# Attention's column factors applied behind the transpose, and a feed-forward that works channel-major

## The chip, the cores and the metric

One core of a Trainium2 chip runs the whole kernel. The metric is the device time of one execution in microseconds; each time given is a median of several executions. The engines are PE (matrix products and transposes), ACT (activations and copies), DVE (vector operations), POOL (vector operations in SBUF only) and SP (here: DMA issue).

## The reference

The input x is 8 batches of 64 x 16 tokens with 128 channels, in fp32. Three layers follow one another.

```python
# layer 0, attention: 8 heads, each with all 128 channels
scores = einsum('bhlfc,bhmgc->bhlfmg', q, k) / sqrt(c)
a = softmax(scores, axis=4)      # over m (64 positions)
a = softmax(a, axis=5)           # over g (16 features)
z = einsum('bhlfmg,bhmgc->bhlfc', a, v) ...
x1 = layer_norm(x + out_proj(z)); x2 = layer_norm(x1 + relu(x1 @ w1.T + b1) @ w2.T + b2)
# layer 1: two scans over the sequence (forward, backward) on a normalised x2
# layer 2: softmax gate over 64 experts, top 8, two-layer experts; result added to the residual
```

Two softmaxes stand one behind the other: the first is normalised over m for each g (16 row sums of 64), the second over g for each m (64 column sums of 16).

## The kernel before, in words

The program runs stage after stage: `setup`, `attention`, `feed_forward`, `scans`, `route`, `experts`. Each stage is a block in which every engine has its own list of instructions; semaphores order them. The order on each engine is written by hand.

**Attention** (lines 173 to 533). The query-key product of a head is written as x_q times a folded weight `w_score` times x_k. A tile is 128 queries by 1024 keys of one head; the keys are ordered g-major, so a tile is 16 groups of 64. There are 8 batches x 2 halves x 8 heads = 128 units of 4 tiles, 512 tiles. All engines walk over a step number n; each function takes the tile that its lag gives it.

- PE at step n: `score(n)` (two products of 512 columns, L292), now and then `prepare` (transposes of the next batch, L270) and `ask` (the unit's q product, L281), `weigh` (two of eight products of the transposed tile with x_tok, L303), `join` (L312), `end`, and `turn(n-6)` (eight transposes of the finished tile, in two halves of four, L327).
- ACT at step n: `turn_copy(n-7)` (two 128x512 copies from PSUM into a_t, L376), `u_copy` (L383), `second(n-3)` (exponential over 1024, L418), `far(n-1)` (eight exponentials of 64 out of PSUM, six of them with a row sum, L406), `ask_copy` (L367), `near(n-1)` (exponential over the other 512, L413).
- DVE at step n: `top(n-1)` (negated maxima, L484), `row_sums(n-2)` (ten of 16 groups, L512), `column_inverse(n-5)` (L507), `row_inverse(n-2)` (L519), `shift(n-1)` (L493), `column_sums(n-4)` (64 sums of 16 over 1024 elements, L501).
- POOL at step n: `rows(n-2)` (times the row inverses, L453), `columns(n-5)` (times the column inverses, L458), and at a batch half's end `add` (L464).

What leaves PE through the double buffer `ps_t` (2 x 512 columns: the prepares, asks, ends and both halves of each turn) goes by a list of fills: fill i waits until fill i-2 has been emptied by ACT (`place`, L259). The scores have a double buffer `ps_s` of their own; score(t) waits for the far exponentials and the shift of tile t-2. Eight tiles s are kept in SBUF.

**Feed-forward** (lines 560 to 849). 16 groups of 4 x 128 tokens go through a pipeline of depth 7. x is loaded again and added to acc (L841); three layer norms are token-major: statistics on DVE (L790, L797), the power -0.5 on POOL for the three norms at once (12 elements, L759), the normalisation on DVE (L805), gains and biases on POOL (128x512 each, five in a group: L763, L767, L769, L773, L777). PE transposes z, makes the hidden layer (8 passes, L688), the second product as 4 x 4 groups of 128x128 token-major (L694), transposes u and makes dt (L680). The weights are loaded at the stage's beginning, after attention has ended. A loop holds four steps.

## Time and profile before

| | us |
|---|---|
| median of 3 runs | 3898.36 (3898.2 to 3901.86) |
| the profiled execution: its time | 3901.18 |
| the profiled execution: its span | 3899.5 |
| PE busy | 3639.3 (93%) |
| DVE busy | 3259.5 (84%) |
| ACT busy | 3259.0 (84%) |
| POOL busy | 2924.3 (75%) |

The span is the time from the first to the last instruction of the profiled execution; busy times are shares of it. Records of ACT's instructions overlap, as the next one starts while the last one drains: the distance between two starts tells what an instruction costs, its own length how long its result takes. "x4" merges four instructions of one kind that follow each other; the length is then that of all four. PE's fp32 products of 512 columns are recorded as two passes each.

### The profile page before, as it was taken

How to read it: one execution, taken by the hardware profiler on the slowest of the kernel's cores; microseconds unless marked ns; L12 is line 12 of the kernel's file. 1: busy time of each engine (PE TensorE's matmuls, PEld its weight loads, DVE VectorE, ACT ScalarE, POOL GpSimd, SP SyncE). 2: the span in 40 equal slices, each digit the busy share in tenths (PEclk: the TensorE clock that was granted, in tenths of full speed). 3: DMA queues.
4: the chain of work that ended last, by engine and by line, in shares of the span. 5: the costliest groups of instructions: out<-in, count | busy, mean ns of one | idle time of the engine just before them, and what ended most of it. 6: DMA issues, size and time to landing. Idle time of an engine off the chain costs nothing. (4 is left out here: it accounts for less than half of the span.)

```text
span 3899.5 us, 58069 instructions
## 1 busy us (share of the span) xinstructions
PE 3639.3 (93%) x15228; PEld 2138.7 (55%) x15228; DVE 3259.5 (84%) x5059; ACT 3259.0 (84%) x11218; POOL 2924.3 (75%) x2076
## 2 busy tenths in 40 slices
PE   7999999999999999999999999996776999999877
PEld 4555555555555555555555555543554777777555
DVE  5999999999999999999999999993866777776531
ACT  6999999999999999999999999992224777777531
POOL 4888888888888888888888888884652888888600
PEclk8999999999999999999999999998886999999768
DMA  1000000000000000000000000001101211121316
GB/s 44 1 1 1 12 1 1 12 1 1 12 1 1 1 12 1 1 12 1 1 12 1 1 1 1 1 1 41 36 27 37 56 57 58 55 59 58 109 65 244
DMA packets 84852, 100.85 MB, mean 26 GB/s; under 512 B 10424, under 2 KB 46716, under 8 KB 84540
## 3 DMA queue, kind: packets, MB, share of 16 engines
q1 hardware_dynamic: 83228, 95.99, 8.1%
q8 instruction: 121, 1.98, 0.2%
q14 instruction: 191, 1.56, 0.1%
q10 hardware_dynamic: 1312, 1.31, 0.1%
HBM read 84.17 MB, written 4.72 MB: 23 GB/s over the span
## 5 line engine op out<-in xcount | busy, mean ns | idle before, releaser
L406 ACT ACTIVATE a_s<-a_ps_s,a_minus_top 128x64 f32<-128x64 f32 x4096 | 1288.7, 651 | 5.7 <-DVE a_minus_top L484 5.6
L453 POOL TENSOR_TENSOR a_s<-a_s,a_row_inv 128x1024 f32<-128x1024 f32 x512 | 974.8, 1904 | 417.8 <-DVE a_row_inv L519 416.3
L458 POOL TENSOR_TENSOR a_s<-a_s,a_col_inv 128x1024 f32<-128x1024 f32 x512 | 1213.1, 2370 | 0.0
L406 ACT ACTIVATION_READ_ACCUMULATOR a_s<-a_ps_s,a_minus_top 128x1 f32 x3072 | 1029.6, 553 | 0.0
L292 PE MATMUL a_ps_s<-a_x_k,a_q_t 128*128 128x512 f32 x2048 | 994.7, 608 | 35.2 <-ACT a_s L406 7.7
L501 DVE TENSOR_REDUCE a_col_sum<-a_s 128x64 f32<-128x1024 f32 x512 | 994.5, 1942 | 0.0
L303 PE MATMUL a_ps_u<-a_a_t,x_tok 128*128 128x512 f32 x2048 | 964.1, 593 | 2.8 <-ACT a_u_t L383 2.8
L376 ACT ACTIVATE a_a_t<-a_ps_t 128x512 f32<-128x512 f32 x1024 | 722.3, 913 | 20.9 <-PE a_ps_t L36 20.8
L418 ACT ACTIVATE a_s<-a_s 128x1024 f32<-128x1024 f32 x512 | 700.1, 1367 | 0.4 <-POOL a_s L453 0.4
L36 PEld LDWEIGHTS a_ps_t<-ident,a_s 128*128 128x128 f32 x4096 | 475.4, 141 | 321.4 <-issue 260.6
L303 PEld LDWEIGHTS a_ps_u<-a_a_t,x_tok 128*128 128x128 f32 x2048 | 387.3, 190 | 480.6 <-issue 476.5
L484 DVE TENSOR_REDUCE a_minus_top<-a_ps_s 128x16 f32<-128x1024 f32 x512 | 622.1, 1215 | 11.9 <-PE a_ps_s L292 11.9
L36 PE MATMUL a_ps_t<-ident,a_s 128*128 128x128 f32 x4096 | 556.9, 275 | 27.5 <-ACT a_z_rows L396 16.5
L413 ACT ACTIVATE a_s<-a_s,a_q_bk 128x512 f32<-128x512 f32 x512 | 556.2, 1086 | 0.0
L292 PEld LDWEIGHTS a_ps_s<-a_x_k,a_q_t 128*128 128x128 f32 x2048 | 349.5, 190 | 339.5 <-issue 251.3
L512 DVE TENSOR_REDUCE a_row_sum<-a_s 128x10 f32<-128x640 f32 x512 | 416.0, 812 | 90.6 <-ACT a_s L413 90.6
L493 DVE SCALAR_TENSOR_TENSOR a_s<-a_ps_s,a_q_bk,a_minus_top 128x512 f32<-128x512 f32 x512 | 334.3, 653 | 0.1
L1252 DVE SCALAR_TENSOR_TENSOR m_half<-m_ps,m_cw,m_half 128x512 f32<-128x512 f32 x288 | 215.3, 748 | 111.1 <-ACT m_half L1112 107.3
L507 DVE RECIPROCAL a_col_inv<-a_col_sum 128x64 f32<-128x64 f32 x512 | 278.0, 543 | 0.3 <-POOL a_s L458 0.3
L1112 ACT ACTIVATE m_half<-m_ps,m_cb,m_cw 128x512 f32<-128x512 f32 x96 | 74.6, 778 | 143.9 <-PE m_ps L1010 118.8
L1161 ACT ACTIVATE m_reach<-m_reach,m_total 128x128 f32<-128x128 f32 x512 | 162.0, 389 | 5.1 <-DMA m_reach<-sums 5.1
L1223 POOL TENSOR_TENSOR m_weight<-m_decay,m_bc 128x512 f32<-128x512 f32 x128 | 163.1, 1274 | 0.0
(240 smaller groups left out, 4709.1 us busy)
## 6 DMA issues: line engine op xcount, KB each, us to landing
m_reach<-sums SPq DMA_DIRECT2D x128, 256.0 KB, 3.2
ring_w<-in_L_ffn_weight SPq DMA_DIRECT2D x128, 256.0 KB, 6.9
x_in<-in_x SPq DMA_DIRECT2D x8, 512.0 KB, 4.5
x_tok<-in_x SPq DMA_DIRECT2D x16, 256.0 KB, 5.6
f_x<-in_x SPq DMA_DIRECT2D x16, 256.0 KB, 2.8
u_t_all<-f_u_t SPq DMA_DIRECT2D x16, 256.0 KB, 2.3
m_c_t<-m_bc_t SPq DMA_DIRECT2D x32, 128.0 KB, 2.3
out<-e_out SPq DMA_DIRECT2D x16, 256.0 KB, 2.3
```

What stands on the lines that cost most here:

```text
L36: return nc.tensor.transpose(out, in_, ident)
L292: last = nc.tensor.matmul(ps_s[:, t % 2, half * 512:half * 512 + 512], q_t[:, u % 2, j * P:(j + 1) * P], x_k[:, b % 2, half * 512:half * 5 ...
L303: last = nc.tensor.matmul(ps_u[:], x_tok[:, b % 2, i, :], a_t[:, u % 2, i, :], start=(i == 0), stop=(i == TILES - 1))
L376: nc.scalar.activation(a_t[:, u % 2, 4 * half:4 * half + 4, j * P:(j + 1) * P], ps_t[:, i % 2, :].rearrange("p (i q) -> p i q", q=P), ACT. ...
L406: last = nc.scalar.activation(s[:, t % RING, g * L:(g + 1) * L], ps_s[:, t % 2, g * L:(g + 1) * L], ACT.Exp, bias=minus_top[:, t % 2, g:g ...
L413: nc.scalar.activation(s[:, t % RING, 0:NEAR * L], s[:, t % RING, 0:NEAR * L], ACT.Exp, bias=q_bk[:, b % 2, UNIT * part + t % UNIT, h:h + ...
L418: nc.scalar.activation(s[:, t % RING], s[:, t % RING], ACT.Exp).then_inc(exp2, 1)
L453: pool.tensor_tensor(view, view, row_inv[:, t % 2, :, None].to_broadcast([P, F, L]), ALU.mult).then_inc(scaled1, 1)
L458: pool.tensor_tensor(view, view, col_inv[:, t % 2, None, :].to_broadcast([P, F, L]), ALU.mult).then_inc(scaled2, 1)
L484: nc.vector.tensor_reduce(minus_top[:, t % 2], ps_s[:, t % 2].rearrange("p (g m) -> p g m", g=F), AX.X, ALU.max, negate=True).then_inc(max ...
L501: nc.vector.tensor_reduce(col_sum[:, t % 2], s[:, t % RING].rearrange("p (g m) -> p m g", g=F), AX.X, ALU.add).then_inc(col_summed, 1)
L512: nc.vector.tensor_reduce(row_sum[:, t % 2, 0:DVE_SUMS], s[:, t % RING].rearrange("p (g m) -> p g m", g=F)[:, 0:DVE_SUMS, :], AX.X, ALU.ad ...
```

## The change

In attention the tile is no longer multiplied by the column inverses before it is transposed. Instead:

- POOL adds the tile's two halves, and the halves of that (`tree(n-4)`: 512 and 256 elements), and DVE's column sums go over the 256 that are left.
- DVE makes the inverses at step n for tile n-4; PE transposes these 128x64 (`flip(n-5)`) into ps_t, as a fill of the same list; ACT copies the 64x128 result twice, to partitions 0 to 63 and 64 to 127 of `c_t` (`flip_copy(n-5)`, between far and near).
- PE turns tile n-5 in the same step (before: n-6), and DVE empties each half out of ps_t by a multiplication with c_t into a_t (`scale(n-6, half)`), where ACT made a copy.
- All eight far exponentials have a row sum on ACT, and DVE sums the eight near groups (before: ten).
- POOL adds x and the bias row to acc once a batch (`base_rows`), and `add` adds z to that.

SP loads the weights of feed-forward and scans behind the last batch of attention. Feed-forward is written out for all groups (no loop): x is not loaded again; the normalisation is an ACT activation with scale and bias (shift = -mean x rstd, made on POOL); the first norm's gain and bias are applied by ACT as it copies the transposed z; the second product is channel-major (four products of 512 columns), DVE adds bias and z in one operation, PE transposes back; u is copied straight into u_t; POOL takes each norm's power alone (4 elements).

```diff
+                if 0 <= n - 5 < N:
+                    add("flip", n - 5)
+                    add("turn", n - 5, 0)
+                    add("turn", n - 5, 1)
...
+                    sp.wait_ge(based, b - 1)
                 load_batch(sp, d, k, b)
+            load_ffn_weights(sp, d, k["fw"])
+            load_scan_weights(sp, d, k["mw"])
...
-                if i >= 2:
-                    pe.wait_ge(emptied, i - 1)
+                if i >= 2 and kinds[i - 2][0] == "turn":
+                    pe.wait_ge(scaled2, nth[kinds[i - 2]])
+                elif i >= 2:
+                    pe.wait_ge(emptied, nth[kinds[i - 2]])
                 return ps_t[:, i % 2, :]
...
+            def flip(t):
+                out = place(fill["flip", t])
+                pe.wait_ge(col_inverted, t + 1)
+                transpose(nc, out[0:L, 0:P], col_inv[:, t % 2, :], k["ident"][:]).then_inc(filled, 1)
             def turn(t):
-                pe.wait_ge(scaled2, t + 1)
+                pe.wait_ge(exp2, t + 1)
...
-                if 0 <= n - 6 < N:
-                    turn(n - 6)
+                if 0 <= n - 5 < N:
+                    flip(n - 5)
+                    turn(n - 5)
...
-            def turn_copy(t):
-                u, j = t // UNIT, t % UNIT
-                for half in range(2):
-                    i = fill["turn", t, half]
-                    act.wait_ge(filled, i + 1)
-                    if j == 0 and half == 0 and u >= 2:
-                        act.wait_ge(weighted, u - 1)
-                    nc.scalar.activation(a_t[:, u % 2, 4 * half:4 * half + 4, j * P:(j + 1) * P], ps_t[:, i % 2, :].rearrange("p (i q) -> p i q", q=P),
-                                         ACT.Copy).then_inc(emptied, 1)
...
+            def flip_copy(t):
+                i = fill["flip", t]
+                act.wait_ge(filled, i + 1)
+                if t >= 2:
+                    act.wait_ge(scaled2, 2 * (t - 1))
+                nc.scalar.activation(c_t[0:L, t % 2, :], ps_t[0:L, i % 2, 0:P], ACT.Copy)
+                nc.scalar.activation(c_t[L:P, t % 2, :], ps_t[0:L, i % 2, 0:P], ACT.Copy).then_inc(emptied, 1)
...
-                    total = {} if g < DVE_SUMS else {"accum_out": row_sum[:, t % 2, g:g + 1]}
                     last = nc.scalar.activation(s[:, t % RING, g * L:(g + 1) * L], ps_s[:, t % 2, g * L:(g + 1) * L], ACT.Exp,
-                                                bias=minus_top[:, t % 2, g:g + 1], **total)
+                                                bias=minus_top[:, t % 2, g:g + 1], accum_out=row_sum[:, t % 2, g:g + 1])
...
+            def base_rows(b):
+                pool.wait_ge(k["batch_loaded"][b % 2], 48 * (b // 2 + 1))
+                pool.tensor_tensor(k["acc"][:, b * TILES:(b + 1) * TILES, :], k["x_in"][:, b % 2], k["bias_row"][:, None, :].to_broadcast([P, TILES, C]),
+                                   ALU.add).then_inc(based, 1)
...
-            def columns(t):
-                pool.wait_ge(col_inverted, t + 1)
-                view = s[:, t % RING].rearrange("p (g m) -> p g m", g=F)
-                pool.tensor_tensor(view, view, col_inv[:, t % 2, None, :].to_broadcast([P, F, L]), ALU.mult).then_inc(scaled2, 1)
+            def tree(t):
+                pool.wait_ge(exp2, t + 1)
+                if t >= 1:
+                    pool.wait_ge(quartered, t)
+                pool.tensor_tensor(half_sum[:], s[:, t % RING, 0:T // 2], s[:, t % RING, T // 2:T], ALU.add).then_inc(halved, 1)
+                pool.wait_ge(halved, t + 1)
+                if t >= 2:
+                    pool.wait_ge(col_summed, t - 1)
+                pool.tensor_tensor(part_sum[:, t % 2], half_sum[:, 0:T // 4], half_sum[:, T // 4:T // 2], ALU.add).then_inc(quartered, 1)
             def add(u):
                 b, part, h = unit(u)
-                pool.wait_ge(emptied, fill["end", u] + 1)
+                pool.wait_ge(emptied, nth["end", u])
+                pool.wait_ge(based, b + 1)
                 out = k["acc"][:, b * TILES + UNIT * part:b * TILES + UNIT * part + UNIT, :]
-                pool.tensor_tensor(out, z_rows[:], k["bias_row"][:, None, :].to_broadcast([P, UNIT, C]), ALU.add).then_inc(added, 1)
+                pool.tensor_tensor(out, out, z_rows[:], ALU.add).then_inc(added, 1)
...
+                if 0 <= n - 4 < N:
+                    tree(n - 4)
                 if 0 <= n - 2 < N:
                     rows(n - 2)
-                if 0 <= n - 5 < N:
-                    columns(n - 5)
...
-                dve.wait_ge(exp2, t + 1)
-                nc.vector.tensor_reduce(col_sum[:, t % 2], s[:, t % RING].rearrange("p (g m) -> p m g", g=F), AX.X, ALU.add).then_inc(col_summed, 1)
+                dve.wait_ge(quartered, t + 1)
+                nc.vector.tensor_reduce(col_sum[:, t % 2], part_sum[:, t % 2].rearrange("p (g m) -> p m g", m=L), AX.X, ALU.add).then_inc(col_summed, 1)
             def column_inverse(t):
                 dve.wait_ge(col_summed, t + 1)
                 if t >= 2:
-                    dve.wait_ge(scaled2, t - 1)
-                nc.vector.reciprocal(col_inv[:, t % 2], col_sum[:, t % 2]).then_inc(col_inverted, 1)
+                    dve.wait_ge(filled, fill["flip", t - 2] + 1)
+                nc.vector.reciprocal(col_inv[:, t % 2, :], col_sum[:, t % 2]).then_inc(col_inverted, 1)
+            def scale(t, half):
+                u, j = t // UNIT, t % UNIT
+                i = fill["turn", t, half]
+                dve.wait_ge(filled, i + 1)
+                if half == 0:
+                    dve.wait_ge(emptied, nth["flip", t])
+                if j == 0 and half == 0 and u >= 2:
+                    dve.wait_ge(weighted, u - 1)
+                nc.vector.tensor_tensor(a_t[:, u % 2, 4 * half:4 * half + 4, j * P:(j + 1) * P], ps_t[:, i % 2, :].rearrange("p (i q) -> p i q", q=P),
+                                        c_t[:, t % 2, None, :].to_broadcast([P, 4, P]), ALU.mult).then_inc(scaled2, 1)
...
+                if 0 <= n - 6 < N:
+                    scale(n - 6, 0)
                 if 0 <= n - 2 < N:
                     row_sums(n - 2)
-                if 0 <= n - 5 < N:
-                    column_inverse(n - 5)
+                if 0 <= n - 6 < N:
+                    scale(n - 6, 1)
                 if 0 <= n - 2 < N:
                     row_inverse(n - 2)
+                if 0 <= n - 4 < N:
+                    column_sums(n - 4)
                 if 0 <= n - 1 < N:
                     shift(n - 1)
                 if 0 <= n - 4 < N:
-                    column_sums(n - 4)
+                    column_inverse(n - 4)
...
+            def hidden(i):
+                pe.wait_ge(z_copied, i + 1)
+                for j in range(FC):
+                    if FC * i + j >= 2:
+                        pe.wait_ge(h_copied, FC * i + j - 1)
+                    nc.tensor.matmul(ps_h[:, j % 2, :], w1_t[:, j, :], z_t[:, i % 2, :], start=True, stop=True).then_inc(h_made, 1)
+            def back(i):
+                if i >= 1:
+                    pe.wait_ge(t_added, i)
+                for j in range(FC):
+                    pe.wait_ge(h_copied, FC * i + j + 1)
+                    last = nc.tensor.matmul(ps_y[:], w2_t[:, j, :], h_t[:, j, :], start=(j == 0), stop=(j == FC - 1))
+                last.then_inc(y_made, 1)
...
+            steps((hidden, 0), (turn_t, 1), (turn_z, -1), (back, 0), (turn_u, 2), (steps_of, 3))
...
+            def normalize(m, i, out, src):
+                act.wait_ge(ready[m], i + 1)
+                for j in range(GROUP):
+                    last = nc.scalar.activation(out[:, j, :], src[:, j, :], ACT.Identity, bias=shift[:, m, i % 2, j:j + 1], scale=rstd[:, m, i % 2, j:j + 1])
+                last.then_inc(unit[m], 1)
...
+            def z_copy(i):
+                act.wait_ge(z_turned, i + 1)
+                if i >= 2:
+                    act.wait_ge(t_added, i - 1)
+                nc.scalar.activation(z_t[:, i % 2, :], ps_z[:], ACT.Identity, bias=cols[:, BE1:BE1 + 1], scale=cols[:, G1:G1 + 1]).then_inc(z_copied, 1)
...
+            steps((relu, 0), (unit_u, 2), (z_copy, -1), (unit_z, -2), (unit_t, 1), (u_copy, 2))
...
+            def root(m):
+                def part(i):
+                    q = i % 2
+                    pool.wait_ge(averaged[m], i + 1)
+                    if i >= 2:
+                        pool.wait_ge(unit[m], i - 1)
+                    pool.tensor_tensor(rstd[:, m, q], mean_var[:, m, q, :, 1], eps[:], ALU.add).then_inc(eps_added[m], 1)
+                    pool.tensor_tensor(shift[:, m, q], mean_var[:, m, q, :, 0], minus[:], ALU.mult).then_inc(turned_sign[m], 1)
+                    pool.wait_ge(eps_added[m], i + 1)
+                    pool.tensor_tensor(rstd[:, m, q], rstd[:, m, q], power[:], ALU.pow).then_inc(rooted[m], 1)
+                    pool.wait_ge(rooted[m], i + 1)
+                    pool.wait_ge(turned_sign[m], i + 1)
+                    pool.tensor_tensor(shift[:, m, q], shift[:, m, q], rstd[:, m, q], ALU.mult).then_inc(ready[m], 1)
+                return part
+            def gain(i):
+                pool.wait_ge(unit[LN2], i + 1)
+                pool.tensor_tensor(t[:, i % 2], t[:, i % 2], w["rows"][:, 0, None, :].to_broadcast([P, GROUP, C]), ALU.mult).then_inc(gained, 1)
+                pool.wait_ge(gained, i + 1)
+                pool.tensor_tensor(acc(i), t[:, i % 2], w["rows"][:, 1, None, :].to_broadcast([P, GROUP, C]), ALU.add).then_inc(kept, 1)
+            steps((root(LN3), 2), (root(LN1), -2), (root(LN2), 1), (gain, 1))
...
+            def add_back(i):
+                dve.wait_ge(y_made, i + 1)
+                if i >= 2:
+                    dve.wait_ge(t_turned, i - 1)
+                nc.vector.scalar_tensor_tensor(out=y_t[:, i % 2, :], in0=ps_y[:], scalar=cols[:, B2:B2 + 1], in1=z_t[:, i % 2, :],
+                                               op0=ALU.add, op1=ALU.add).then_inc(t_added, 1)
...
+            steps((add_back, 1), (see_kept, 2), (see_rows, -2), (see_t, 1), (add_dt, 4 - 1))
...
```

## Rows read from the trace of the kernel before

**Rows 1.** Stretch of attention: busy us (count) of PE, PEld, DVE, ACT, POOL; granted PE clock.

```profile
1000.00:2000.00 1000.00, 980.91 (x3478) 515.22 (x3476) 964.22 (x1184) 995.15 (x3682) 842.78 (x405) 1.00 0.02 4
```

**Rows 2.** Timeline of PE in attention; columns: start us, length us, engine, line, operation.

```profile
1521.58 1.02 PE L281 MATMUL a_ps_t<-a_x_q,w_score 128*128 128x512 f32 x2
1522.43 1.88 PE L303 MATMUL a_ps_u<-a_a_t,x_tok 128*128 128x512 f32 x4
...
1525.01 1.18 PE L36 MATMUL a_ps_t<-ident,a_s 128*128 128x128 f32 x8
1526.03 1.88 PE L292 MATMUL a_ps_s<-a_x_k,a_q_t 128*128 128x512 f32 x4
...
1530.34 1.91 PE L292 MATMUL a_ps_s<-a_x_k,a_q_t 128*128 128x512 f32 x4
...
1541.51 1.02 PE L281 MATMUL a_ps_t<-a_x_q,w_score 128*128 128x512 f32 x2
```

**Rows 3.** Timeline of ACT over one tile.

```profile
1531.37 1.36 ACT L418 ACTIVATE a_s<-a_s 128x1024 f32<-128x1024 f32 x1
1532.32 1.02 ACT L406 ACTIVATE a_s<-a_ps_s,a_minus_top 128x64 f32<-128x64 f32 x3
1532.91 0.53 ACT L406 ACTIVATION_READ_ACCUMULATOR a_s<-a_ps_s,a_minus_top 128x1 f32 x1
...
1534.45 1.08 ACT L413 ACTIVATE a_s<-a_s,a_q_bk 128x512 f32<-128x512 f32 x1
1535.06 1.44 ACT L376 ACTIVATE a_a_t<-a_ps_t 128x512 f32<-128x512 f32 x2
1536.02 1.43 ACT L418 ACTIVATE a_s<-a_s 128x1024 f32<-128x1024 f32 x1
```

**Rows 4.** Timeline of DVE over one tile.

```profile
1532.28 0.65 DVE L493 SCALAR_TENSOR_TENSOR a_s<-a_ps_s,a_q_bk,a_minus_top 128x512 f32<-128x512 f32 x1
1532.85 1.96 DVE L501 TENSOR_REDUCE a_col_sum<-a_s 128x64 f32<-128x1024 f32 x1
1534.72 1.22 DVE L484 TENSOR_REDUCE a_minus_top<-a_ps_s 128x16 f32<-128x1024 f32 x1
1535.86 0.81 DVE L512 TENSOR_REDUCE a_row_sum<-a_s 128x10 f32<-128x640 f32 x1
1536.58 0.54 DVE L507 RECIPROCAL a_col_inv<-a_col_sum 128x64 f32<-128x64 f32 x1
...
1537.15 0.65 DVE L493 SCALAR_TENSOR_TENSOR a_s<-a_ps_s,a_q_bk,a_minus_top 128x512 f32<-128x512 f32 x1
```

**Rows 5.** Groups by line from the later stages; after the bar busy us, mean ns.

```profile
L1223 POOL TENSOR_TENSOR m_weight<-m_decay,m_bc 128x512 f32<-128x512 f32 x128 | 163.1, 1274 | 0.0
...
L1503 POOL TENSOR_TENSOR r_rstd<-r_rstd,r_power 128x4 f32<-128x4 f32 x16 | 16.3, 1020 | 1.2
...
L1679 ACT ACTIVATE e_y_quad<-e_ps_y 128x128 f32<-128x128 f32 x16 | 4.4, 278 | 34.9 <-PE e_ps_y L1641 34.9
```

**Rows 6.** Timeline of attention's drain.

```profile
2629.24 9.32 POOL L458 TENSOR_TENSOR a_s<-a_s,a_col_inv 128x1024 f32<-128x1024 f32 x4
...
2654.80 0.60 ACT L389 ACTIVATE a_z_t<-a_ps_z 128x512 f32<-128x512 f32 x1 [1.22 <-PE a_ps_z L312]
...
2655.45 0.65 PE L36 MATMUL a_ps_t<-ident,a_z_t 128*128 128x128 f32 x4 [0.69 <-ACT a_z_t L389]
2656.14 0.60 ACT L396 ACTIVATE a_z_rows<-a_ps_t 128x512 f32<-128x512 f32 x1 [0.74 <-PE a_ps_t L36]
```

**Rows 7.** The same view over feed-forward.

```profile
2658.00:2928.00 270.00, 188.27 (x906) 126.96 (x907) 174.53 (x674) 71.99 (x116) 156.71 (x132) 0.80 0.12 38
```

**Rows 8.** Timeline of feed-forward: one group apart on POOL, and statistics on DVE.

```profile
2770.12 0.21 POOL L757 TENSOR_TENSOR f_rstd<-f_mean_var,f_eps 128x12 f32<-128x12 f32 x1 [2.82 <-DVE f_mean_var L797]
...
2778.97 0.86 DVE L790 BATCH_NORM_STATS2 f_stats<-f_t 128x6 f32<-128x128 f32 x4
...
2784.24 0.21 POOL L757 TENSOR_TENSOR f_rstd<-f_mean_var,f_eps 128x12 f32<-128x12 f32 x1 [2.81 <-DVE f_mean_var L797]
```

More of the change, by code:

```diff
@@ L644, in _, with steps @@
+        def steps(*parts):
+            for n in range(-2, GROUPS + 4):
+                for part, lag in parts:
+                    if 0 <= n - lag < GROUPS:
+                        part(n - lag)
         @block.tensor
         def _(pe):
[L646 to L652 removed]
@@ L696, in _ @@
-            steps(pe, step)
+            pe.wait_ge(w["loaded"], 16 * w["loads"])
+            for i, (src, out) in enumerate(((w["w1"], ps_h[:, 0]), (w["w2"], ps_h[:, 1]))):
+                for j in range(FC):
+                    last = transpose(nc, out[:, j * P:(j + 1) * P], src[:, j, :], k["ident"][:])
+                last.then_inc(w_turned, 1)
+            transpose(nc, ps_y[:, 0:FC + 3], w["vec"][:], k["ident"][0:FC + 3, 0:FC + 3]).then_inc(w_turned, 1)
+            pe.wait_ge(w_copied, 3)
```

412 lines of the change are left out of this document (154 added, 258 removed).

## The prediction

> **What bounds the kernel now.** I read the busy shares by stage first. Attention takes about two thirds of the span. In a thousand microseconds of it ACT is busy 995 us, PE 981, DVE 964 and POOL 843, at full granted clock [rows 1]. Three engines within a few per cent of each other mean that no one of them can be relieved for long: the next one stands right behind it. So I priced one tile (one 128 x 1024 score block; there are 512, and four of them make a unit) on each engine, from the timelines.
>
> On **PE** a tile without extras goes from score to score in 4.31 us [rows 2]. Two transforms of it (score and weigh) are four passes of 128x512 each, 0.43 us a pass (six passes, weigh and join, take 22.43 to 25.01), so 1.72 each, and the eight transposes take the remaining 0.87, or 0.108 each. A unit adds an ask and a join, 0.86 each. A unit of pure PE work is therefore 4 x 4.31 + 1.72 = 18.96 us. The units in fact come 19.93 us apart (the asks at 1521.58 and 1541.51) [rows 2]: PE stands 0.97 us in each unit, 0.24 us a tile, and this is all that a relief of the other engines can win in the steady part.
>
> On **ACT** the tile beginning at 1531.37 takes 4.65 us without a gap: second exponential 0.95, eight far exponentials 2.13, near exponential 0.61, two turn copies 0.96 [rows 3]. On **DVE** the tile beginning at 1532.28 takes 4.87: shift 0.57, column sums 1.87, maximum 1.14, row sums 0.72, the two reciprocals 0.57 [rows 4]. These are the stalls that PE sees.
>
> **The change, ACT.** The two turn copies go (-0.96). Two more exponentials get a row sum: without one the 64-wide exponential is (32.91 - 32.32) / 3 = 0.20, with one the six of them take 34.45 - 32.91 = 1.54 less a first start, some 0.29 each [rows 3], so +0.2. Two copies of 64 partitions x 128 come in. The nearest row is a 128x128 copy out of PSUM, 278 ns from start to end [rows 5]. A second one starts behind the first after something between 0.20 (64 wide) and 0.48 (512 wide, half of 0.96) [rows 3]; I take 0.19, as a plain copy has no row sum to wait for. The pair costs 0.4 of issue and 0.47 to its end. ACT's tile becomes 4.65 - 0.96 + 0.2 + 0.4 = 4.3.
>
> **DVE.** Column sums over 1024 elements (1.87) become sums over 256, a quarter of the slope plus a start, 0.5. Row sums go over 512 instead of 640, 0.59. Two multiplications 128x512 with an input in PSUM are added; the shift has this form, 0.57 each. The tile becomes 4.87 - 1.37 - 0.13 + 1.14 = 4.5.
>
> **POOL.** A multiplication of 1024 elements goes and two additions of 512 and 256 come: 1.27 by the row of that width [rows 5] and half of it. POOL spent 843 us on some 197 tiles (1184 DVE instructions, six to a tile), 4.28 each [rows 1], and now does less. The once-a-batch base rows and the sum onto acc are covered by the same slack, about 0.5 us a tile; without it they would cost 2.5 us x 8 = 20. The SP queue gets two weight loads behind the last batch load and nothing waits behind them; the loads of x a second time fall away.
>
> **PE, which decides.** It gets one more transpose, the flip of the column factors, 0.108, and with it a **round trip inside the step**. The two buffers of ps_t are now filled in the order flip, first half, second half. The second half takes the flip's buffer and so waits until ACT has made both copies, and that is waited for by everything behind it on PE: the rest of the turn, then the next score. Count from the flip's start. The flip's result is there after 0.28: four transposes after a stop are seen for 0.65 [rows 6], less three starts of 0.108 and some restart. From a result on PE to ACT's start are 0.04 us (2655.45 + 0.65 to 2656.14), from ACT's end to PE's start 0.05 (2654.80 + 0.60 to 2655.45) [rows 6]. ACT needs 0.47. A second semaphore that ACT looks at, and PE's restart, I put at 0.05 together. Sum 0.28 + 0.04 + 0.47 + 0.05 + 0.05 = 0.89. PE has only the flip and the first half to do meanwhile, 0.108 + 0.43 = 0.54. The stall is 0.35 us a tile. It holds if ACT is ready when the flip comes: its work from the copies to the next flip (4.3, and 4.8 with the unit's own copy) fits in PE's tile of 4.77, as does DVE's 4.5, though that with little to spare.
>
> A unit is then 18.96 + 4 x (0.108 + 0.35) = 20.79 us against 19.93: **+0.86 x 128 units = +110 us**. PE takes over ACT's place as the bound. Bounds of the stall: 0.2, if the pair of copies ends after 0.32, and 0.46, if the two run one after the other without overlap, 0.56. That is +33 and +166 us. Even without any stall the flips alone would fill 0.43 of the 0.97 us that PE stands in a unit.
>
> At its end attention gets shorter. Four column multiplications in a row stand on POOL for 9.3 us in the drain [rows 6]; now only the last tile's key sums and inverse stand there. I take -12 us, between -5 and -18. The turnovers of the batches I take at nothing: the same fills, one more wait.
>
> The page that prices this step speaks against the change. The Trainium skill, ScalarE: Activation LUTs, section Rules for kernel authors, budgets about 0.3 us for each ACTIVATE plus 0.83 ns an element. The slope agrees with this trace (278 ns at 128 columns, about 600 at 512), the fixed part does not: it would be 0.17 here. By this page of the Trainium skill two copies end after up to 0.81 us, the stall is 0.69 and attention loses 284 us.
>
> **Feed-forward.** It is 270 us for 16 groups, PE busy 188 us of it at a granted clock of 0.80 [rows 7]. Groups come 14.1 us apart (2770.12 to 2784.24) [rows 8]; 16 of them are 226, and the other 44 us are its start, with the loads of weights and first rows, and its drain. The change loads the weights under attention, keeps x in acc, and moves normalisation from DVE to ACT and takes three of five 128x512 POOL operations away. POOL now does three roots a group of 4 elements: the power takes 1.02 [rows 5], three small ones 0.25 each (0.21 and a gap [rows 8]), so 1.8 a root. What closes the loop is its order: kept(i-2) to its statistics on DVE 1.25 (0.86 and the aggregates [rows 8]), root 1.8, the other two roots 3.6, four normalising ACTIVATEs 1.2, two additions on POOL 2.6, hand-offs 0.3: 10.8 us. PE has 16 passes, 12 transposes and 8 small products, 9.1 us at full clock, 11.4 at a clock of 0.80. I take 11.3. Then 4 us of weight turning, 20 of filling, 15 x 11.3 = 170, and 8 of drain make 202: **-68 us**. Bounds: -85 (10.2 a group), and -27 if groups stay 14.1 apart (4 + 20 + 15 x 14.1 + 8 = 243).
>
> **Sum.** +110 - 12 - 68 = +30 us. The profiled execution has a span of 3899.5 and a time of 3901.2, which is 2.8 above the median of 3898.4; I add to the median: **3928 us**, 0.8% slower.
>
> **The rivals.** First, *the round trip is short* (the other side). If ACT's pair ends early, the stall shrinks. Attention breaks even at a stall of 0.14, and the whole kernel, with -80 us from elsewhere, at 0.29; that is 0.06 us under my sum. At 0.2 the time is 3898 + 33 - 80 = 3851. For it: the sum has three terms without a row of their own. Against it: the flip and the start-up latencies have rows. Chance 0.28.
>
> Second, *the copies run one behind the other, or DVE's tile becomes the bound*. At a stall of 0.46 the time is 3898 + 166 - 80 = 3984. For it: DVE has only 0.25 us to spare, waits for the near exponential (which now stands behind the flip copies on ACT), and each 0.1 us a tile is 51 us. Chance 0.12.
>
> Third, *the copies stand behind a backlog in ACT*. ACT's records in the steady part last longer than their work: a pair of 512-wide copies 1.44 us for starts 0.48 apart [rows 3], where a single one takes 0.60 [rows 6], so some 0.36 of backlog. If that is still there when the flip comes, the stall is 0.35 + 0.36 = 0.71, which is 3898 + 4 x 0.36 x 128 + 30 = 4112. Against it: ACT will have waited for the flip, and a wait empties it. Chance 0.03. The rule of the Trainium skill quoted above (ScalarE: Activation LUTs) would give about this time, by another road.
>
> Fourth, *feed-forward does not speed up*, because PE's clock falls or the loop is longer: groups stay at 14.1 us and only the start is saved, 3898 + 98 - 27 = 3969. For it: the lower clock in this stage [rows 7], and a low clock stretches 16 passes. Against it: PE gets denser. Chance 0.08.
>
> Between them lies the forecast, 3880 to 3960, with 0.49.
>
> **How the numbers follow.** Measurement can tell about 0.2% from no change, 8 us. The first rival gives nearly all of faster, 0.28. The forecast's lower edge, where stall and feed-forward cancel, gives 0.10 of no change. The rest is slower, 0.62. The forecast's own range is 3880 to 3960; the overall one reaches to the first and the second rival: 3850 to 3990.
>
> **What would show it.** In the profile after, steady units stand some 20.8 us apart; PE's second half of the turn waits for c_t's copies in every tile; ACT and DVE are seen waiting, ACT for PE's flip; POOL is under 80%. Feed-forward is near 200 us, POOL its busiest engine, the normalising DVE rows are gone. I am wrong if PE's wait for c_t is under 0.25 us, if DVE shows no gaps in attention, or if groups stay 14 us apart.

## The result, and the profile after

The kernel after takes **3973.68 us** (median; 3967.85 to 3975.08) against 3898.32 in the same comparison: ratio 1.0188, 95% interval 1.0171 to 1.0206, so 75 us slower. The forecast was 3928, 30 us slower. The sign, and where it comes from, came out as argued; two terms of the sum were too kind (ACT's part of the round trip, and the drain), and the feed-forward got its forecast time in another way than the text said. The profiled execution has a span of 3973.4 us and a time of 3975.07.

By stage, from the first to the last record of each (last score tile and attention's end taken apart), the two profiled executions differ so:

| stretch | before, us | after, us | difference | forecast |
|---|---|---|---|---|
| first score to last score | 2580.3 | 2721.8 | +141.5 | +110 |
| drain of attention | 41.7 | 38.7 | -3.0 | -12 |
| attention's end to the start of the scans | 269.5 | 201.7 | -67.8 | -68 |
| scans, route, experts | | | +2.9 | 0 |
| sum | | | +73.6 | +30 |

The two spans differ by 73.9; the 0.3 that are left lie ahead of the first score.

First the stretch of attention that was read before, busy us and counts of PE, PEld, DVE, ACT, POOL, then the granted PE clock:

```profile
1000.00:2000.00 1000.00, 960.79 (x3480) 497.65 (x3481) 884.62 (x1494) 914.39 (x3852) 734.92 (x573) 1.00 0.02 4
```

Beside [rows 1] every engine is busy for less of the same thousand microseconds: PE 981 to 961, DVE 964 to 885, ACT 995 to 914, POOL 843 to 735. Work was taken from three engines, and time was lost all the same: now all of them wait for a chain through two of them. The PE timeline of one tile, the shape of [rows 2]:

```profile
1530.72 1.88 PE L313 MATMUL a_ps_u<-a_a_t,x_tok 128*128 128x512 f32 x4
1532.44 0.27 PE L36 MATMUL a_ps_t<-ident,a_col_inv 128*64 128x128 f32 x1
1532.55 0.60 PE L36 MATMUL a_ps_t<-ident,a_s 128*128 128x128 f32 x4
1533.35 0.66 PE L36 MATMUL a_ps_t<-ident,a_s 128*128 128x128 f32 x4 [0.20 <-ACT a_c_t L391]
1533.85 1.88 PE L302 MATMUL a_ps_s<-a_x_k,a_q_t 128*128 128x512 f32 x4
```

The flip starts at 1532.44 (the transpose out of a_col_inv), the first half of the turn follows, and then PE stands until 1533.35: the bracket says 0.20 us of idle time, released by ACT's L391, the second of the copies into c_t. The 0.20 is what is left after the modelled ends of the matmuls; counted from starts, the second half would have gone at 1532.55 + 0.43 = 1532.98 and went 0.37 later, and its four transposes then take 0.50 to the next score instead of 0.43. That is the whole stall, 0.44 us by these starts; from score to score ordinary tiles stand 4.84 us apart, which is 4.31 + 0.108 + 0.42, and a unit takes 3 x 4.84 + 6.56 = 21.08 us. ACT on the same stretch:

```profile
1532.75 0.27 ACT L390 ACTIVATE a_c_t<-a_ps_t 64x128 f32<-64x128 f32 x1 [0.24 <-PE a_ps_t L36]
1533.03 0.27 ACT L391 ACTIVATE a_c_t<-a_ps_t 64x128 f32<-64x128 f32 x1
1533.33 0.72 ACT L426 ACTIVATE a_s<-a_s,a_q_bk 128x512 f32<-128x512 f32 x1
```

DVE goes on 0.09 us behind the end of the pair:

```profile
1533.39 0.69 DVE L543 TENSOR_TENSOR a_a_t<-a_ps_t,a_c_t 128x512 f32<-128x512 f32 x1
1534.08 0.69 DVE L549 TENSOR_REDUCE a_row_sum<-a_s 128x8 f32<-128x512 f32 x1
```

ACT waits for the flip (its result can be read 0.31 us after the flip's start), makes the first copy at 1532.75 and starts the second only 0.28 later; the second ends at 1533.30 and PE starts 0.05 behind it. So the round trip is 0.31 + 0.28 + 0.27 + 0.05 = 0.91 us, of which PE can fill 0.54. In [rows 3] ACT had no gap; here it stands 0.24 us before the first copy, so it is no backlog that makes the copies late. The groups by line say the same over the whole span (behind the bar busy us, mean ns, then the idle time ahead of the group and what ended most of it):

```profile
L471 POOL TENSOR_TENSOR a_s<-a_s,a_row_inv 128x1024 f32<-128x1024 f32 x512 | 973.4, 1901 | 667.9 <-DVE a_row_inv L556 667.9
...
L543 DVE TENSOR_TENSOR a_a_t<-a_ps_t,a_c_t 128x512 f32<-128x512 f32 x1024 | 702.4, 686 | 298.3 <-ACT a_c_t L391 240.5
...
L36 PE MATMUL a_ps_t<-ident,a_s 128*128 128x128 f32 x4096 | 641.8, 280 | 113.8 <-ACT a_c_t L391 102.5
L36 PEld LDWEIGHTS a_ps_t<-ident,a_s 128*128 128x128 f32 x4096 | 453.1, 141 | 398.9 <-ACT a_c_t L391 220.8
...
L390 ACT ACTIVATE a_c_t<-a_ps_t 64x128 f32<-64x128 f32 x512 | 138.2, 270 | 213.0 <-PE a_ps_t L36 213.0
```

DVE's multiplications, PE's turn and its weight loads all end their idle time on a_c_t, and ACT's first copy ends its own (213.0 us) on PE. POOL, whose work was cut most, now stands 667.9 us for a row inverse that comes with each tile: nothing is late because of it.

Feed-forward, over 202 us from its start, and 80 us of its even part alone:

```profile
2788.00:2990.00 202.00, 163.59 (x580) 84.53 (x578) 70.62 (x462) 134.18 (x289) 112.69 (x229) 0.93 0.00 1
2850.00:2930.00 80.00, 69.92 (x266) 36.64 (x266) 33.07 (x222) 58.99 (x128) 50.25 (x102) 1.00 0.00 1
```

The stage is as short as forecast, but **PE** is its busiest engine (164 of 202 us), ACT the second with 134, and POOL, named for this place, the third with 113. One group, all engines, cut to the chain that closes it:

```profile
2872.44 0.88 DVE L811 BATCH_NORM_STATS2 f_stats<-acc 128x6 f32<-128x128 f32 x4 [3.92 <-POOL acc L797]
...
2873.81 0.20 POOL L784 TENSOR_TENSOR f_rstd<-f_mean_var,f_eps 128x4 f32<-128x4 f32 x1 [1.41 <-DVE f_mean_var L816]
...
2874.11 1.02 POOL L787 TENSOR_TENSOR f_rstd<-f_rstd,f_power 128x4 f32<-128x4 f32 x1
...
2875.50 1.65 ACT L731 ACTIVATE f_u<-acc,f_shift,f_rstd 128x128 f32<-128x128 f32 x4 [1.96 <-POOL f_shift L790]
...
2877.05 0.76 ACT L753 ACTIVATE f_z_t<-f_ps_z,f_cols 128x512 f32<-128x512 f32 x1
...
2877.71 1.64 ACT L731 ACTIVATE f_z<-acc,f_shift,f_rstd 128x128 f32<-128x128 f32 x4
2878.28 0.20 POOL L790 TENSOR_TENSOR f_shift<-f_shift,f_rstd 128x4 f32<-128x4 f32 x1
...
2879.25 1.48 ACT L731 ACTIVATE f_t<-f_ps_t,f_shift,f_rstd 128x128 f32<-128x128 f32 x4
...
2880.81 1.26 POOL L795 TENSOR_TENSOR f_t<-f_t,fw_rows 128x512 f32<-128x512 f32 x1 [2.33 <-ACT f_t L731]
...
2882.15 1.27 POOL L797 TENSOR_TENSOR acc<-f_t,fw_rows 128x512 f32<-128x512 f32 x1
...
2883.45 0.68 DVE L811 BATCH_NORM_STATS2 f_stats<-acc 128x6 f32<-128x128 f32 x3 [3.91 <-POOL acc L797]
```

From one group's statistics to the next one's are 11.01 us (2872.44 to 2883.45), 10.8 in the forecast's loop. But the middle of the loop is another: behind the first root ACT does third normalisation, z copy, first and second normalisation without a gap, 2875.50 to 2880.73. The second and third root lie beside that row and are over at 2878.48, 0.77 us before ACT asks for the last of them at 2879.25. The prediction put the roots one behind the other into the loop (3.6 us) and only four of the ACTIVATEs (1.2).

### The profile page after: what moved, and what is told of

Read it like the earlier page. It is cut to its first block and busy times, and to the rows that moved or that the text cites. A ratio compares the mean times of both kernels' runs of the same rounds, so it can differ in the third digit from the quotient of the medians.

```text
span 3973.4 us, 63319 instructions
## 1 busy us (share of the span) xinstructions
PE 3698.7 (93%) x15420; PEld 2125.4 (53%) x15420; DVE 3081.9 (78%) x5875; ACT 3241.7 (82%) x12418; POOL 2707.7 (68%) x2698
## 5 line engine op out<-in xcount | busy, mean ns | idle before, releaser
L471 POOL TENSOR_TENSOR a_s<-a_s,a_row_inv 128x1024 f32<-128x1024 f32 x512 | 973.4, 1901 | 667.9 <-DVE a_row_inv L556 667.9
L543 DVE TENSOR_TENSOR a_a_t<-a_ps_t,a_c_t 128x512 f32<-128x512 f32 x1024 | 702.4, 686 | 298.3 <-ACT a_c_t L391 240.5
L419 ACT ACTIVATION_READ_ACCUMULATOR a_s<-a_ps_s,a_minus_top 128x1 f32 x4096 | 878.8, 215 | 0.0
L36 PE MATMUL a_ps_t<-ident,a_s 128*128 128x128 f32 x4096 | 641.8, 280 | 113.8 <-ACT a_c_t L391 102.5
L477 POOL TENSOR_TENSOR a_half_sum<-a_s 128x512 f32<-128x512 f32 x512 | 650.5, 1270 | 0.4 <-POOL a_part_sum L481 0.4
L431 ACT ACTIVATE a_s<-a_s 128x1024 f32<-128x1024 f32 x512 | 533.5, 1042 | 0.5 <-POOL a_s L471 0.5
L481 POOL TENSOR_TENSOR a_part_sum<-a_half_sum 128x256 f32<-128x256 f32 x512 | 373.4, 729 | 40.2
L426 ACT ACTIVATE a_s<-a_s,a_q_bk 128x512 f32<-128x512 f32 x512 | 369.9, 723 | 12.9
L549 DVE TENSOR_REDUCE a_row_sum<-a_s 128x8 f32<-128x512 f32 x512 | 350.8, 685 | 3.4 <-ACT a_s L426 3.3
L390 ACT ACTIVATE a_c_t<-a_ps_t 64x128 f32<-64x128 f32 x512 | 138.2, 270 | 213.0 <-PE a_ps_t L36 213.0
L527 DVE TENSOR_REDUCE a_col_sum<-a_part_sum 128x64 f32<-128x256 f32 x512 | 262.1, 512 | 10.5 <-POOL a_part_sum L481 10.3
```

The source lines that it names most:

```text
L36: return nc.tensor.transpose(out, in_, ident)
L419: last = nc.scalar.activation(s[:, t % RING, g * L:(g + 1) * L], ps_s[:, t % 2, g * L:(g + 1) * L], ACT.Exp, bias=minus_top[:, t % 2, g:g ...
L426: nc.scalar.activation(s[:, t % RING, 0:NEAR * L], s[:, t % RING, 0:NEAR * L], ACT.Exp, bias=q_bk[:, b % 2, UNIT * part + t % UNIT, h:h + ...
L431: nc.scalar.activation(s[:, t % RING], s[:, t % RING], ACT.Exp).then_inc(exp2, 1)
L471: pool.tensor_tensor(view, view, row_inv[:, t % 2, :, None].to_broadcast([P, F, L]), ALU.mult).then_inc(scaled1, 1)
L477: pool.tensor_tensor(half_sum[:], s[:, t % RING, 0:T // 2], s[:, t % RING, T // 2:T], ALU.add).then_inc(halved, 1)
```

## The experiments

Theory: attention loses 4 x 128 times what the round trip PE, ACT, ACT, PE exceeds the work that PE has between the flip and the second half of the turn; the feed-forward saves its own share, and the two add up. Rivals: the loss comes from the added work on ACT or DVE; the second copy is dear because both copies read the same columns, or write the same columns of c_t; the feed-forward is bound by POOL's roots. Each kernel was timed in three rounds against the kernel before. A difference to after is one of medians from different comparisons, in which the median of the kernel before lay between 3892.68 and 3898.32.

**The two halves alone.** First the new attention with the old feed-forward; against after, attention loses its base rows and early loads:

```diff
-            base_rows(0)
...
-            load_ffn_weights(sp, d, k["fw"])
...
-                pool.tensor_tensor(out, out, z_rows[:], ALU.add).then_inc(added, 1)
+                pool.tensor_tensor(out, z_rows[:], k["bias_row"][:, None, :].to_broadcast([P, UNIT, C]), ALU.add).then_inc(added, 1)
```

> Attention as changed, feed-forward as before (weights and x loaded in its own stage, bias row added with z). If the two parts add up, the 141 us that attention's scores took longer and the 3 us that its drain took less are all that is left: 3898 + 138 = 4036 us. If they interact (the weight loads under attention, the base rows on POOL), the time is under 4020 or over 4050.

4037.79 us, ratio 1.0362 [1.0345, 1.0379]. Then the new feed-forward with the old attention, to which these lines are added against before:

```diff
+            base_rows(0)
...
+            load_ffn_weights(sp, d, k["fw"])
...
-                pool.tensor_tensor(out, z_rows[:], k["bias_row"][:, None, :].to_broadcast([P, UNIT, C]), ALU.add).then_inc(added, 1)
+                pool.tensor_tensor(out, out, z_rows[:], ALU.add).then_inc(added, 1)
```

> Attention as before (with base rows on POOL and the weights loaded under it), feed-forward as changed. If the parts add up: 3898 - 68 = 3830 us. Base rows stand on a POOL that was 84% busy: if they are on the path, up to 2.5 us x 8 more, 3850. Rival: the loads under attention are what gains, and then feed-forward's 14.1 us a group would come back, 3870.

3830.45 us, ratio 0.9827 [0.9811, 0.9844]. Against 3896.46, the kernel before of this comparison, the halves are +141.3 and -66.0, together +75.3: the whole change, with nothing left over. The feed-forward with its early loads and base rows costs attention nothing: from first to last score this kernel takes 2580.1 us, the kernel before 2580.3.

**One copy more.** A third copy between the two, into a spare tile:

```diff
     nc.scalar.activation(c_t[0:L, t % 2, :], ps_t[0:L, i % 2, 0:P], ACT.Copy)
+    nc.scalar.activation(extra[L:P, t % 2, :], ps_t[0:L, i % 2, 0:P], ACT.Copy)
     nc.scalar.activation(c_t[L:P, t % 2, :], ps_t[0:L, i % 2, 0:P], ACT.Copy).then_inc(emptied, 1)
```

> The changed kernel with one more copy of the flip's result, between the two, to a spare tile. Theory (PE waits for the round trip in each tile): the copies stand 0.28 us apart, each tile goes from 4.84 to 5.12, 0.28 x 512 = 143 us, 4117 us. Rival (DVE's multiplications or ACT's work set the tile, the wait for the copies is only where it shows): ACT has some 0.4 us to spare in a tile of 4.84, so less than 50 us, under 4024.

4053.19 us, ratio 1.0403 [1.0385, 1.042]: 80 us over after. That lies between the two expectations; it can't be read as either. ACT's timeline says why:

```profile
1535.66 0.27 ACT L390 ACTIVATE a_c_t<-a_ps_t 64x128 f32<-64x128 f32 x1 [0.89 <-PE a_ps_t L36]
1535.94 0.27 ACT L391 ACTIVATE a_extra<-a_ps_t 64x128 f32<-64x128 f32 x1
1536.11 0.26 ACT L392 ACTIVATE a_c_t<-a_ps_t 64x128 f32<-64x128 f32 x1
1536.39 0.72 ACT L427 ACTIVATE a_s<-a_s,a_q_bk 128x512 f32<-128x512 f32 x1
```

From the first copy to the second are 0.28 us, from the second to the third 0.17. The tile grew by those 0.17 (5.01 against 4.84), and 0.17 x 512 is 87 (in the profiled executions attention grew by 79; two tiles in each batch have cover for part of it, 5.81 against 5.72). So the copies are on the path one for one, as the theory says, and the price of a copy is not the same in each place. What differs: the second writes partitions 64 to 127 behind one that wrote 0 to 63; the third writes the same partitions as the one ahead of it.

**Where the second copy writes.** Two kernels put the second copy into a spare tile and leave c_t's upper half at 1, which POOL writes once ahead of attention. Half of the columns stay unscaled, and the number of instructions in a tile is that of after. One writes partitions 0 to 63, the other 64 to 127.

```diff
-    nc.scalar.activation(c_t[L:P, t % 2, :], ps_t[0:L, i % 2, 0:P], ACT.Copy).then_inc(emptied, 1)
+    nc.scalar.activation(other[0:L, t % 2, :], ps_t[0:L, i % 2, 0:P], ACT.Copy).then_inc(emptied, 1)
```

and, in the other kernel, `other[L:P, t % 2, :]` in the same place.

> The second copy writes partitions 0 to 63 of a spare tile. Theory A (change of partitions): the second starts 0.17 after the first and the tile falls to some 4.73, 0.11 x 512 = 56 us less, 3918 us. Theory C (a copy of 64 partitions, or the first one behind a wait, always takes 0.28): nothing changes, 3974. Theory B gives 3923 too, and the run before this one tells it from A.

3911.2 us, ratio 1.0031 [1.0021, 1.0042].

> The second copy writes partitions 64 to 127 of a spare tile instead of c_t (whose upper half keeps the value 1, so half of the columns are not scaled). In the third-copy run a copy to a spare tile's partitions 64 to 127 came 0.28 us after the first, and the next one, to the same partitions, 0.17 after that. Theory A (the gap comes with the change of the output's partitions): 0.28 stays, 3974 us as the changed kernel. Theory B (it comes because both copies write the same columns): the gap falls to 0.17 to 0.19, 0.1 x 512 = 51 us less, 3923.

3970.47 us, ratio 1.0185 [1.0168, 1.0202], the same as after's 1.0188. ACT's timelines, first partitions 0 to 63:

```profile
1530.74 0.27 ACT L391 ACTIVATE a_c_t<-a_ps_t 64x128 f32<-64x128 f32 x1 [0.34 <-PE a_ps_t L36]
1530.91 0.26 ACT L392 ACTIVATE a_other<-a_ps_t 64x128 f32<-64x128 f32 x1
1531.07 0.71 ACT L427 ACTIVATE a_s<-a_s,a_q_bk 128x512 f32<-128x512 f32 x1
```

and partitions 64 to 127:

```profile
1529.96 0.27 ACT L391 ACTIVATE a_c_t<-a_ps_t 64x128 f32<-64x128 f32 x1 [0.24 <-PE a_ps_t L36]
1530.24 0.27 ACT L392 ACTIVATE a_other<-a_ps_t 64x128 f32<-64x128 f32 x1
1530.54 0.72 ACT L427 ACTIVATE a_s<-a_s,a_q_bk 128x512 f32<-128x512 f32 x1
```

Both copies last 0.26 to 0.27 us; only the start of the next one moves, 0.17 or 0.28 behind, and the instruction behind the upper one waits as long again (0.30 against 0.16). So 0.11 us a tile, 59 us of the kernel, hang on this: of the 75 that the change costs, the greater part. That the same columns are read twice is not the reason, as both kernels do that; nor is it that both copies write c_t, as the one with partitions 64 to 127 doesn't, and keeps the 0.28.

The starts and lengths say more. With the output moved to partition 64 the next instruction starts 0.01 to 0.03 us behind the end of the one ahead of it; otherwise it starts some 0.1 before that end. And it goes by the change, not by the move from input partition 0 to output partition 64 as such: in the third-copy kernel the last copy has this move and follows at 0.17, while the near exponential behind it, back at output partition 0, follows at 0.28. The number of partitions doesn't count either: in the kernel with one copy (below) the near exponential, over 128 partitions from 0, follows the copy of 0 to 63 at 0.17 (median of 510). As all these inputs start at partition 0, a changed first output partition and a changed distance from input to output are not told apart.

**One copy only.** c_t's upper half stays at 1 here too, so half of the columns are not scaled.

```diff
-    nc.scalar.activation(c_t[0:L, t % 2, :], ps_t[0:L, i % 2, 0:P], ACT.Copy)
-    nc.scalar.activation(c_t[L:P, t % 2, :], ps_t[0:L, i % 2, 0:P], ACT.Copy).then_inc(emptied, 1)
+    nc.scalar.activation(c_t[0:L, t % 2, :], ps_t[0:L, i % 2, 0:P], ACT.Copy).then_inc(emptied, 1)
```

> The changed kernel without the second copy of the flip (partitions 64 to 127 of c_t keep the value 1, so half of the columns are not scaled). Theory: the round trip shrinks by the 0.28 us from the first copy's start to the second's, the tile goes from 4.84 to 4.56, 0.28 x 512 = 143 us less than the changed kernel: 3830 us. Rival (the wait is only partly on the path): less than half of that, over 3900.

3830.24 us, ratio 0.9822 [0.9806, 0.9839]. The tile is 4.56 us, a stall of 0.14 instead of 0.42, and the second copy is worth 143 us by the medians, 139 by the profiled spans. Its distance from the first gives 0.28 x 512 = 143.

**The flip earlier.** The flip and its copies are issued ahead of weigh on PE, in the same step, with nothing added or left out; ACT makes its copies at the corresponding place.

```diff
+                if 0 <= n - 5 < N:
+                    flip(n - 5)
                 if 10 <= n and (n - 10) // UNIT < UNITS:
                     weigh((n - 10) // UNIT, (n - 10) % UNIT)
...
                 if 0 <= n - 5 < N:
-                    flip(n - 5)
                     turn(n - 5)
```

> The changed kernel with the flip issued before weigh instead of after it, so that four passes (1.72 us) lie between flip and turn. Nothing else changes, not even an instruction. Theory: the stall of 0.42 us goes whole, a unit takes 18.96 + 4 x 0.108 = 19.39 instead of 21.08, 216 us less: 3758 us. Rival (work of DVE or ACT sets the tile): DVE's seven instructions take about 4.66 us and ACT reaches the flip's copies only after the far exponentials; if either binds, the tile stays at 4.7 to 4.84 and the gain is under 100 us, over 3875.

3775.77 us, ratio 0.9682 [0.9665, 0.97]: 198 us under after, 121 under the kernel before of its own comparison. PE's timeline:

```profile
1536.20 1.88 PE L303 MATMUL a_ps_s<-a_x_k,a_q_t 128*128 128x512 f32 x4
1537.92 0.27 PE L36 MATMUL a_ps_t<-ident,a_col_inv 128*64 128x128 f32 x1
1538.03 1.88 PE L314 MATMUL a_ps_u<-a_a_t,x_tok 128*128 128x512 f32 x4
1539.75 1.04 PE L36 MATMUL a_ps_t<-ident,a_s 128*128 128x128 f32 x8
1540.62 1.88 PE L303 MATMUL a_ps_s<-a_x_k,a_q_t 128*128 128x512 f32 x4
```

Between the flip at 1537.92 and the turn at 1539.75 lie weigh's four passes, 1.72 us, and the turn now runs as one row of eight without a wait. A tile is 4.42 = 4.31 + 0.108, what the prediction had as PE's work without any stall. The same instructions, in another order, turn the change from 75 us slower into 121 faster. This rules out the added work of ACT and DVE as the cause: it is all still there. Of the 18 us over the expected 3758 some 16 are three places in nearly every batch, with 6.14 us for the other tiles of their kind. One takes 7.66, which is 1.52 more, where after has 0.44 more; two take 6.72, which is 0.58 more, where after has nothing. What is late in them was not looked into.

**One copy of 128 partitions.** PE makes the flip twice, the second time as a product with the identity into partitions 64 to 127 of the same PSUM tile, and ACT copies once.

```diff
-    transpose(nc, out[0:L, 0:P], col_inv[:, t % 2, :], k["ident"][:]).then_inc(filled, 1)
+    transpose(nc, out[0:L, 0:P], col_inv[:, t % 2, :], k["ident"][:])
+    nc.tensor.matmul(out[L:P, 0:P], col_inv[:, t % 2, :], k["ident"][:], start=True, stop=True).then_inc(filled, 1)
...
-    nc.scalar.activation(c_t[0:L, t % 2, :], ps_t[0:L, i % 2, 0:P], ACT.Copy)
-    nc.scalar.activation(c_t[L:P, t % 2, :], ps_t[0:L, i % 2, 0:P], ACT.Copy).then_inc(emptied, 1)
+    nc.scalar.activation(c_t[:, t % 2, :], ps_t[:, i % 2, 0:P], ACT.Copy).then_inc(emptied, 1)
```

> PE makes the flip twice, the second time as a product with the identity into partitions 64 to 127, and ACT copies 128 partitions once; the result is that of the changed kernel. Theory: PE pays 0.108 + 2 x 0.108 before the first half, the result is there at about 0.49, the copy ends at 0.49 + 0.04 + 0.27, PE is released at 0.85 after the flip's start, where the first half would end at 0.75; stall 0.1 and a restart of 0.05; tile 4.31 + 0.32 + 0.15 = 4.78, 30 us less than the changed kernel: 3944 us. Rival (number of ACT instructions in the tile counts, not the round trip): one copy less is 0.28, 3830.

4012.49 us, ratio 1.0286 [1.0263, 1.031]: 39 us slower than after, a miss for both expectations.

```profile
1530.34 0.27 PE L36 MATMUL a_ps_t<-ident,a_col_inv 128*64 128x128 f32 x1
1530.55 0.43 PE L335 MATMUL a_ps_t<-ident,a_col_inv 128*64 128x128 f32 x2
1530.91 1.10 PE L36 MATMUL a_ps_t<-ident,a_s 128*128 128x128 f32 x8
1531.84 1.88 PE L302 MATMUL a_ps_s<-a_x_k,a_q_t 128*128 128x512 f32 x4
```

ACT's wait is gone from PE's row, as meant: the eight transposes run through. But the product is two instructions, and from the flip to the turn are 0.57 us (1530.34 to 1530.91) where the transpose alone takes 0.108; the turn itself takes 0.93 instead of 0.87. The tile is 4.93, PE busy 998 of 1000 us: 0.51 us of work in place of 0.42 us of stall. The expectation had priced the product like a transpose.

**ACT's row in the feed-forward.** Last, the reading of the group's loop. On ACT the z copy goes ahead of the third normalisation:

```diff
-            steps((relu, 0), (unit_u, 2), (z_copy, -1), (unit_z, -2), (unit_t, 1), (u_copy, 2))
+            steps((relu, 0), (z_copy, -1), (unit_u, 2), (unit_z, -2), (unit_t, 1), (u_copy, 2))
```

> The kernel after, with one order changed on ACT in the feed-forward: the copy of the turned z of the next group goes ahead of the third normalisation instead of behind it. The question is what closes the loop of a group, 11.01 us in the trace of after. Theory A, read from that trace: POOL's last addition onto acc, statistics on DVE (1.40), the first root on POOL (1.69), then a row on ACT without a gap (third normalisation, z copy, first and second normalisation, 5.23), then the two additions on POOL (2.60 and hand-offs). The second and third root lie beside ACT's row and end 0.77 us before ACT needs them. The z copy is 0.66 of ACT's row and its input is there 1.8 us before the row begins, so the group becomes 10.35 us, the stage 10 us shorter, 3963 us. Theory B, the loop that the prediction summed: the three roots one behind the other close it; then the order on ACT is worth nothing, 3974. Theory C: PE, the busiest engine of the stage, closes it; 3974 as well, but PE would show no wait before its third pass of hidden.

3955.38 us, ratio 1.0157 [1.0133, 1.018], beside a kernel before of 3892.68 in this comparison. Its interval just overlaps that of after, 1.0171 to 1.0206, so the times alone don't show the gain, and the trace has to; between the profiled executions the span falls from 3973.4 to 3963.5.

ACT in its feed-forward:

```profile
2871.62 0.78 ACT L753 ACTIVATE f_z_t<-f_ps_z,f_cols 128x512 f32<-128x512 f32 x1 [0.18 <-PE f_ps_z L36]
2873.38 1.65 ACT L731 ACTIVATE f_u<-acc,f_shift,f_rstd 128x128 f32<-128x128 f32 x4 [0.98 <-POOL f_shift L790]
2874.93 1.64 ACT L731 ACTIVATE f_z<-acc,f_shift,f_rstd 128x128 f32<-128x128 f32 x4
...
2881.97 0.78 ACT L753 ACTIVATE f_z_t<-f_ps_z,f_cols 128x512 f32<-128x512 f32 x1 [0.19 <-PE f_ps_z L36]
```

The z copy sits in the time in which ACT waited for the first root, and groups come 10.35 us apart (2871.62 to 2881.97), the expected figure. It is ACT's row that closes the loop, not POOL's second and third root, and not PE. The stage itself is 8.1 us shorter, as the loop doesn't hold the first groups and the last. The rest of the 9.9 is not of this edit: the experts, with the same code, take 121.2 us here and 124.0 in after, and scans and route, unchanged too, differ by 2.0 and 1.3 in opposite directions.

Both orders in one kernel:

> The kernel with the flip ahead of weigh (3776 us) and the changed order on ACT in the feed-forward. The two stages don't touch: by theory A 3776 - 10 = 3766 us, by theories B and C 3776.

3764.2 us, ratio 0.9661 [0.9636, 0.9685]: the lowest median of all. Against the early flip alone, 0.9682, the two intervals overlap, so that the 10 us expected aren't shown by the times; in the profiled executions the feed-forward is 7.8 us shorter, the span 5.8.

## Why the prediction was off by the size

- **PE takes over from ACT by a round trip in the step: right.** The stall stands in every tile, as the rows on c_t show, and moving the flip alone takes it all away.
- **The round trip of 0.89 us: the step that failed.** Its term "ACT needs 0.47" was a second start 0.19 behind the first; it was 0.28 behind, and the pair took 0.55. The result to ACT's start was 0.31 for a forecast of 0.32 and the hand-off back 0.05 as forecast; restart and semaphore, 0.05 in the sum, were about 0.07. The stall was 0.42, not 0.35; a unit took 21.08 against 20.79, over 128 units 37 us. Batch turnovers and the pipeline's start gave some 5 of them back. What came is nearly the first half of the second rival (copies one behind the other, 0.56, a stall of 0.46), which had a chance of 0.12. The value of 0.19 went by the 64-wide exponentials without a row sum in [rows 3]. Those all write the same partitions, and no row had ACT change them: the term was unshown, and the value stood even below the lower of its own bounds, 0.20 and 0.48.
- **The prediction's own sign.** It called itself wrong if PE's wait for c_t were under 0.25 us. The bracket says 0.20, and that is under; the starts say 0.37 to the second half and 0.44 to the next score, and the tile 0.42. The sign set a limit for a wait, as brackets show it, by a stall that was summed from starts.
- **The first rival, a short round trip:** out. Its break-even stall was 0.29 for the whole kernel; the kernel with one copy has 0.14, and is faster than the kernel before (3830.24).
- **The drain, -12: measured -3.** The 9.3 us of POOL work in [rows 6] were counted at more than their face value. PE of the kernel before, over the same time:

```profile
2627.16 1.42 PE L36 MATMUL a_ps_t<-ident,a_s 128*128 128x128 f32 x8 [2.01 <-POOL a_s L458]
2629.84 3.75 PE L303 MATMUL a_ps_u<-a_a_t,x_tok 128*128 128x512 f32 x4 [1.26 <-ACT a_u_t L383]
...
2635.72 1.88 PE L303 MATMUL a_ps_u<-a_a_t,x_tok 128*128 128x512 f32 x4
2637.44 1.04 PE L36 MATMUL a_ps_t<-ident,a_s 128*128 128x128 f32 x8
2638.32 1.88 PE L303 MATMUL a_ps_u<-a_a_t,x_tok 128*128 128x512 f32 x4
```

POOL held PE up once, for 2.01 us. Behind that wait the granted clock fell; it is 0.50 (1.2 GHz) over 2629.8:2633.4, and the four passes of weigh are recorded with 3.75 us instead of 1.88. The two tiles here, the join apart, take 6.4 us more than the 2.6 each that turn and weigh need. Behind them PE has no bracket: while POOL multiplies the last tile PE waits for nothing, so most of POOL's 9.3 us lie beside PE's work. The row that should have been looked at was PE's, under POOL's. The new drain has no such place and a granted clock of 1.00, but its six tiles take 4.8 us more than 2.6 each. Each of them waits for c_t (PE of after; one bracket is 1.55 us, the others are 0.20 or 0.21):

```profile
2766.99 0.66 PE L36 MATMUL a_ps_t<-ident,a_s 128*128 128x128 f32 x4 [1.55 <-ACT a_c_t L391]
...
2770.12 0.66 PE L36 MATMUL a_ps_t<-ident,a_s 128*128 128x128 f32 x4 [0.20 <-ACT a_c_t L391]
```

- **Feed-forward, -68: measured -67.8, by another engine.** That it agrees to 0.2 us is luck. The loop's length was near (10.8 against 11.01) because two errors in it cancelled: the roots too much, ACT's row too little. The sum then took 11.3 a group, for a PE at a granted clock near 0.80; it was 0.93 in this stage and 1.00 in the even part. 15 groups at 11.01 are 4 us less than the 170 of the sum, so its other terms were too small by as much. POOL was named the busiest engine; it was PE. The fourth rival, groups that stay 14.1 us apart, is out.
- **DVE and POOL in attention:** right that neither becomes the bound (DVE 885 of 1000, POOL 68% of the span, under the 80 named). Base rows and weight loads cost nothing: the halves add up.
- **Backlog in ACT, the third rival:** out, as ACT waits for the flips (213.0 us over the span). The prediction also held the budget of the Trainium skill (ScalarE: Activation LUTs, Rules for kernel authors) against the change, by which the pair takes up to 0.81 us. It took 0.55. But the budget of about 0.3 us is stated there for an ACTIVATE whose bias is a `[128,1]` pointer operand, and these copies are written without a bias. So 0.81 priced other instructions than these, and the 0.55 neither bears the budget out nor speaks against it.
- **Smaller slips in the tile sums.** The text gets 0.29 for an exponential with a row sum from "1.54 less a first start"; it comes out only with the 0.20 added, (1.54 + 0.20) / 6. It lets 4.8 us of ACT's work fit in a tile of 4.77; what gives it room is the unit's longest tile, 6.56. Without waits, in the kernel with the early flip, ACT's tile takes 4.50 (forecast 4.3, the pair 0.58 for 0.4) and DVE's 4.56 (forecast 4.5). Both are over PE's 4.42 there, and the ask and join of each unit give them room.
- **The last 2.9 us**, in the route and the experts, have no cause that was looked for. Scatter is likely: with the same code the experts take from 120.9 to 124.0 us in the twelve kernels (124.0 in after), the route from 102.8 to 107.7 (107.7 in after).

## What to carry to other kernels

A result that PE makes, another engine copies and PE waits for costs the trip less the PE work between its two ends: put at least that much work there (here one weigh, 1.72 us for a trip of 0.91), and a change that lost 75 us wins 121. When engines each show idle time that ends on one small tile, look for such a trip and try the order before the operations. And before work is counted as saved in a drain or a loop, look at the other engines over the same stretch: work beside which the bounding engine shows no wait gives nothing back.

## What the runs showed of the hardware

- ACT starts a copy of 64 x 128 out of PSUM 0.17 us behind one that wrote the same partitions, some 0.1 before that one ends. Where the first output partition changes (0, then 64) it starts at 0.28, behind the end; the instruction that goes back to partition 0 pays as much again (0.30 against 0.16). The copy itself lasts 0.27 either way.
- A product with the identity, in fp32, with 64 output partitions and 128 columns, is two instructions and adds 0.51 us to a tile; the transpose of the same block is one and adds 0.108.
- PE needs some 0.07 us more for four transposes after a stop than for four in flow (0.50 against 0.43). Directly behind the product of two instructions the turn of eight takes 0.06 more as well (0.93 against 0.87).
